# Graph attention with a residual layer norm: column norms through DRAM, residual rows written into PSUM

## The edit

The norms `cols` of a group are stored by SP's queue into a DRAM tensor, and two DMAs load them back, each graph's 64 rows of 8 values broadcast to 64 partitions (`spread`, in SBUF). VectorE reads them there. The two matmuls per group and VectorE's operations for them are gone. ScalarE copies the residual rows of tile 2 and of both halves of tile 3 of the second group into their PSUM banks (`seed`), and the out jobs accumulate on top of them; statistics and normalisation of tile 2 read the bank. VectorE's residual addition of tile 2, and the identity matmuls and high and low parts of tile 3, are gone.

```diff
+    SEEDED = {("out", 1, TILES - 2): 1, ("out", 1, TILES - 1, 0): 2, ("out", 1, TILES - 1, 1): 3}
+        cols_dram = nc.dram_tensor("cols_dram", [GROUPS, P, TILES * 2], F32).ap()
 ...
         def _(sp):
+            def spread_cols(g):
+                sp.wait_ge(cols_ready, g * 3 + 3)
+                sp.dma_start(cols_dram[g], cols[:, :, :].rearrange("p t w -> p (t w)")).then_inc(cols_stored, 16)
+                sp.wait_ge(cols_stored, g * 16 + 16)
+                if g > 0:
+                    sp.wait_ge(dist_ready, g)
+                    sp.wait_ge(lang_ready, g)
+                for a in range(2):
+                    rows_a = slice(a * N, (a + 1) * N)
+                    sp.dma_start(spread[rows_a, :, :, :].rearrange("p m t w -> p (m t w)"),
+                                 cols_dram[g, rows_a, :].rearrange("m c -> (m c)").partition_broadcast(N)
+                                 ).then_inc(spread_loaded, 16)
+            spread_cols(0)
+            spread_cols(1)
 ...
         def _(pe):
-            def residual(name):
-                take(name)
-                cols_ = columns_of(name)
-                ...
-                for n, part in enumerate((last_rows_hi, last_rows_lo)):
-                    pe.matmul(bank(name), ident_r[:, :], part[:, cols_], start=(n == 0), stop=False,
-                              skip_group_check=True)
             def out_job(name):
-                if not seeded:
+                if name in SEEDED:
+                    pe.wait_ge(seeded, SEEDED[name])
+                else:
                     take(name)
             def last_out_job():
                 pe.wait_ge(last_kT_ready, 1)
+                pe.wait_ge(seeded, SEEDED[name])
-            def spread(g):
-                pe.wait_ge(cols_d_ready, g * 2 + 2)
-                ...
-                for part in range(2):
-                    last = pe.matmul(aux[:, :], same_graph[:, :], cols_d[:, part].rearrange("p t w m -> p (t w m)"),
-                                     start=(part == 0), stop=(part == 1))
-            spread(0)
-            spread(1)
-            residual(("out", 1, 3, 0))
-            residual(("out", 1, 3, 1))
 ...
         def _(act):
+            def seed(name):
+                _, g, t = name[:3]
                 act.wait_ge(rows_loaded[g], 16)
+                act.wait_ge(ring_drained, job_in(slot_of(JOB[name]) - RING) + 1)
+                act.activation(bank(name), rows[g][:, t, columns_of(name)], ACT.Copy).then_inc(seeded, 1)
-            last_rows_part()
             normalise(1, 0)
+            seed(("out", 1, 2))
             v_part(("v", 1, 3, 0))
+            seed(("out", 1, 3, 0))
+            seed(("out", 1, 3, 1))
             hi(("v", 1, 3, 1), last_v[:, :])
             normalise(1, 1)
 ...
         def _(dve):
             def distances(g):
-                dve.wait_ge(spread_filled, g + 1)
+                dve.wait_ge(spread_loaded, g * 32 + 32)
                 dve.scalar_tensor_tensor(out=dist[:, :, :], in0=sym[:, :, GRAV, :], scalar=-2.0,
-                                         in1=spread_ps[:, :, GRAV, :], op0=ALU.mult,
+                                         in1=spread_by_tile[:, :, GRAV, :], op0=ALU.mult,
                                          op1=ALU.add).then_inc(dist_ready, 1)
-            columns(0)
-            columns(1)
-            last_rows_part()
-            residual(1, 2)
             statistics(1, 2)
```

More of the change, by code:

```diff
@@ L57, in adj_resnorm @@
         kT_ps = aux[:, :].rearrange("p (t n) -> p t n", n=P)
-        spread_ps = aux[:, :].rearrange("p (t w m) -> p t w m", w=2, m=N)
         gram_banks = gram[:, :, :, :].rearrange("p (b t) w n -> p b (t w n)", b=2)
@@ L74, in adj_resnorm @@
         v_hi, v_lo = w_hi[GRAV], w_lo[GRAV]
-        last_rows_hi, last_rows_lo = zT[LANG][:, 0, 0, :], zT[LANG][:, 0, 1, :]
         ripple = sb("ripple", [P, P, 2], F32R)
@@ L83, in adj_resnorm @@
         mask = sb("mask", [P, N])
-        same_graph = sb("same_graph", [P, P], F32R)
         scal = sb("scal", [P, 9])
@@ L104, in adj_resnorm @@
         cols = sb("cols", [P, TILES, 2])
-        cols_r = sb("cols_r", [P, 2, TILES, 2], F32R)
-        cols_d = sb("cols_d", [P, 2, TILES, 2, N], F32R)
+        spread = sb("spread", [P, N, TILES, 2])
         clamped = sb("clamped", [P, TILES])
@@ L120, in adj_resnorm @@
         last_v = sb("last_v", [P, D // 2])
+        spread_by_tile = spread[:, :, :, :].rearrange("p m t w -> p t w m")
         stats = sb("stats", [P, GROUPS * TILES, 2, 6])
@@ L141, in adj_resnorm @@
         ripple_ready = sem("ripple_ready")
-        last_rows_hi_ready = sem("last_rows_hi_ready")
-        last_rows_lo_ready = sem("last_rows_lo_ready")
+        seeded = sem("seeded")
         last_kT_ready = sem("last_kT_ready")
@@ L160, in adj_resnorm @@
         diag_ready = sem("diag_ready")
-        cols_r_ready = sem("cols_r_ready")
-        cols_d_ready = sem("cols_d_ready")
+        cols_stored = sem("cols_stored")
         clamp_ready = sem("clamp_ready")
@@ L165, in adj_resnorm @@
         norm_ready = sem("norm_ready")
-        spread_filled = sem("spread_filled")
+        spread_loaded = sem("spread_loaded")
         lang_ready = sem("lang_ready")
@@ L269, in _ @@
             pool.memset(ident[:, :], 0.0).then_inc(consts, 1)
-            pool.memset(same_graph[:, :].bitcast(F32), 0.0).then_inc(consts, 1)
             pool.memset(minus_half[:, :], -0.5).then_inc(consts, 1)
@@ L277, in _ @@
             pool.memset(kT_lo[:, :, :].bitcast(F32), 0.0).then_inc(consts, 1)
-            pool.wait_ge(consts, 9)
+            pool.wait_ge(consts, 8)
             pool.affine_select(out=ident[:, :], in_=ident[:, :], compare_op=ALU.not_equal, fill=1.0,
                                base=0, pattern=[[-1, P]], channel_multiplier=1).then_inc(consts, 1)
-            pool.wait_ge(own_ready, 4)
+            pool.wait_ge(own_ready, 2)
             pool.tensor_scalar(not_eye[:, :], ident_own[:, :], -1.0, 1.0, ALU.mult, ALU.add).then_inc(consts, 1)
-            pool.wait_ge(consts, 11)
+            pool.wait_ge(consts, 10)
             pool.wait_ge(small_loaded, 64)
@@ L294, in norms @@
                                    ALU.max).then_inc(clamp_ready, 1)
+                if g > 0:
+                    pool.wait_ge(cols_stored, g * 16)
                 pool.tensor_copy(cols[:, :, GRAV], norm2[:, :, GRAV]).then_inc(cols_ready, 1)
@@ L457, in v_job @@
                 last.then_inc(ring_filled, 1)
-            def residual(name):
-                take(name)
-                cols_ = columns_of(name)
-                pe.wait_ge(last_rows_hi_ready, 1)
-                pe.wait_ge(last_rows_lo_ready, 1)
-                for n, part in enumerate((last_rows_hi, last_rows_lo)):
-                    pe.matmul(bank(name), ident_r[:, :], part[:, cols_], start=(n == 0), stop=False,
-                              skip_group_check=True)
             def out_job(name):
                 _, g, t = name[:3]
-                seeded = (g, t) == LAST
                 cols_ = columns_of(name)
@@ L483, in out_job @@
                         pe.wait_ge(ring_drained, JOB[v_name] + 1)
-                    last = pe.matmul(bank(name), a[:, t, :], b[:, t, cols_], start=(n == 0 and not seeded),
-                                     stop=(n == 2), skip_group_check=seeded)
+                    last = pe.matmul(bank(name), a[:, t, :], b[:, t, cols_], start=(n == 0 and name not in SEEDED),
+                                     stop=(n == 2), skip_group_check=name in SEEDED)
                 last.then_inc(ring_filled, 1)
@@ L511, in cross_transposes @@
                 if g == 0:
-                    pe.wait_ge(own_ready, 5)
+                    pe.wait_ge(own_ready, 3)
                 pe.wait_ge(cross_copied, g * 4 + 4)
@@ L517, in cross_transposes, with k_transposes @@
                 last.then_inc(cross_transposed, 1)
-            def spread(g):
-                pe.wait_ge(cols_d_ready, g * 2 + 2)
+            def k_transposes(g):
                 if g > 0:
                     pe.wait_ge(kT_lo_ready, g * 2)
-                for part in range(2):
-                    last = pe.matmul(aux[:, :], same_graph[:, :], cols_d[:, part].rearrange("p t w m -> p (t w m)"),
-                                     start=(part == 0), stop=(part == 1))
-                last.then_inc(spread_filled, 1)
-            def k_transposes(g):
                 pe.wait_ge(k_hi_ready, g + 1)
@@ L634, in kT_part @@
                                        ACT.Copy).then_inc(ready, 1)
-            def last_rows_part():
-                g, t = LAST
+            def seed(name):
+                _, g, t = name[:3]
                 act.wait_ge(rows_loaded[g], 16)
-                act.wait_ge(gram_filled, (g * 2 + LANG) * 2 + 2)
-                act.activation(last_rows_hi, rows[g][:, t, :], ACT.Copy).then_inc(last_rows_hi_ready, 1)
+                act.wait_ge(ring_drained, job_in(slot_of(JOB[name]) - RING) + 1)
```

(23 more changed lines are left out.)

## The program it belongs to

```python
z_l = einsum('bnd,ed->bne', h, W_lang);  z_g = einsum('bnd,ed->bne', h, W_grav);  v = einsum('bnd,ed->bne', h, W_V)
zn  = z_l / max(norm(z_l), 1e-8)
A_l = max(einsum('bnd,bmd->bnm', zn, zn), 0) * not_eye
sq  = sum(z_g * z_g, axis=-1, keepdims=True)
d2  = max(sq + sq^T - 2 * einsum('bnd,bmd->bnm', z_g, z_g), 0)
A_g = exp(-d2 / (2 * sigma**2)) * not_eye
K   = w_l * row_stochastic(A_l * adj) + (1 - w_l) * row_stochastic(A_g * adj)
x   = layernorm(x + einsum('bnm,bmd->bnd', K, v) @ W_O^T)
```

## Where the time went without the edit

| | |
|---|---|
| median of 3 runs | 107.76 us (106.64 to 107.92) |
| profiled execution: its own time | 106.36 us |
| profiled execution: span, slowest core | 104.8 us (cores 104.0 to 104.8) |
| granted TensorE clock, cores | 0.984 to 0.999 |
| busy, share of the span | PE 98.5 us, 94%; PEld 80%; DVE 67%; ACT 44%; POOL 17% |
| chain that ended last, by engine | PE 89%, DVE 4%, issue 2%, ACT 1% |
| TensorE busy in the 40 slices | nine tenths from the second slice to the 38th, then 0 |
| DMA | slices 1 to 13 and 33 to 40, else about 0 |

### One profiled run, no edit

One profiled execution on the slowest core, in us unless ns is written; L12 is line 12 of the kernel. 1 busy time (PEld: TensorE's weight loads), 2 busy tenths in 40 slices (PEclk: granted clock), 3 DMA queues, 4 the chain that ended last, 5 costly groups with the idle time before them and its releaser, 6 DMA issues.

```text
span 104.8 us, 1742 instructions; the slowest of 8 cores (104.0 to 104.8 us)
## 1 busy us (share of the span) xinstructions
PE 98.5 (94%) x482; PEld 83.8 (80%) x482; DVE 70.3 (67%) x150; ACT 46.5 (44%) x91; POOL 18.1 (17%) x56
## 2 busy tenths in 40 slices
PE   5999999999999999999999999999999999999900
PEld 5988888888889988888888888888888888889800
DVE  1246797899671977859448753867377997667860
ACT  2622453986634842222272324711154146846360
POOL 6100003000001000074000000064000506733440
PEclk9999999999999999999999999999999999999996
DMA  1869999999718000000000000000000020250225
GB/s 44 235 175 299 331 301 303 286 259 339 247 59 348 3 0 0 6 0 0 0 0 0 0 0 6 0 3 0 0 0 0 0 86 17 75 221 11 100 101 199
DMA packets 6552, 10.62 MB, mean 101 GB/s; under 512 B 1040, under 2 KB 1808, under 8 KB 6544
## 3 DMA queue, kind: packets, MB, share of 16 engines
q1 hardware_dynamic: 6112, 10.13, 30.0%
q10 hardware_dynamic: 432, 0.39, 1.2%
HBM read 8.42 MB, written 2.10 MB: 100 GB/s over the span
## 4 chain that ended last, share of the span: by engine, by line
PE 89%; DVE 4%; issue 2%; ACT 1%; POOLq 1%; DVEq 0%; ACTq 0%
PE ring L373 21%; PE ring L455 18%; PE ring L356 10%; PE ring L392 9%; PE gram L504 7%; PE gram L373 5%; PE ring L484 3%; PE gram L367 3%; PE cross_T L373 3%; PE aux L373 3%; PE ring L421 3%; DVE stage L891 1%; DVE stats L895 1%; PE gram L363 1%; PE aux L525 1%
## 5 line engine op out<-in xcount | busy, mean ns | idle before, releaser
L770 DVE TENSOR_TENSOR w_lo<-ring,w_hi 128x512 fp32r<-128x512 f32 (+1 forms) x12 | 8.0, 668 | 7.9 <-ACT w_hi L599 7.7
L455 PE MATMUL ring<-w_hi,hT_hi 128*128 128x512 f32 (+1 forms) x36 | 13.3, 369 | 0.0
L455 PE MATMUL ring<-w_lo,hT_hi 128*128 128x512 f32 (+1 forms) x36 | 13.2, 367 | 0.0
L455 PE MATMUL ring<-w_hi,hT_lo 128*128 128x512 f32 (+1 forms) x36 | 13.2, 366 | 0.0
L599 ACT ACTIVATE w_hi<-ring 128x512 fp32r<-128x512 f32 (+1 forms) x12 | 6.9, 578 | 13.2 <-PE ring L455 8.5
L599 ACT ACTIVATE zT<-ring 128x512 fp32r<-128x512 f32 x12 | 7.2, 598 | 12.4 <-PE ring L373 10.4
L373 PE MATMUL ring<-hT_hi,w_hi 128*128 128x512 f32 x32 | 12.5, 392 | 0.0
L373 PE MATMUL ring<-hT_lo,w_hi 128*128 128x512 f32 x32 | 12.5, 390 | 0.0
L373 PE MATMUL ring<-hT_hi,w_lo 128*128 128x512 f32 x32 | 12.5, 390 | 0.0
L774 DVE TENSOR_TENSOR w_lo<-stage,w_hi 128x512 fp32r<-128x512 f32 x16 | 10.6, 685 | 1.5 <-ACT w_hi L591 1.5
L770 DVE TENSOR_TENSOR zT<-ring,zT 128x512 fp32r<-128x512 f32 x12 | 8.2, 690 | 1.4 <-ACT zT L599 1.3
(11 more groups left out here) (146 smaller groups left out, 194.8 us busy)
## 6 DMA issues: line engine op xcount, KB each, us to landing
stage<-x SPq DMA_DIRECT2D x2, 1024.0 KB, 10.3
stage<-xT SPq DMA_DIRECT2D x7, 256.0 KB, 9.0
out<-stage SPq DMA_DIRECT2D x7, 256.0 KB, 2.3
stage<-wT_grav SPq DMA_DIRECT2D x4, 256.0 KB, 8.5
stage<-w_v SPq DMA_DIRECT2D x4, 256.0 KB, 5.3
stage<-wT_o SPq DMA_DIRECT2D x4, 256.0 KB, 7.6
stage<-wT_lang SPq DMA_DIRECT2D x3, 256.0 KB, 7.8
stage<-xT SPq DMA_DIRECT2D x2, 128.0 KB, 2.6
```

What stands on the lines that cost most here:

```text
L455: last = pe.matmul(bank(name), a[g][:, c, tile], b[:, c, cols_], start=(c == 0 and n == 0), stop=(c == DC - 1 and n == 2))
L770: dve.tensor_tensor(dst, bank(name), hi_part.bitcast(F32), ALU.subtract).then_inc(ring_drained, 1)
```

## A guess before measuring

TensorE, busy for 94% of the span, was taken to bound the kernel. At its end -0.94 + 0.8 - 0.48 = -0.6 us gave a predicted 107.1 us, between 106.2 and 107.9.

## On the chip

The kernel now needs 0.9% more time.

| | before | after |
|---|---|---|
| median of 14 runs | 107.77 us (106.51 to 108.21) | 108.35 us (107.02 to 108.57) |
| ratio after to before | | 1.009, 95% interval 1.0046 to 1.0135 |
| profiled execution: its own time | 106.36 us | 107.02 us |
| profiled execution: span, slowest core | 104.8 us | 105.0 us |
| profiled execution: time outside that span | 1.56 us | 2.02 us |

A forecast was written before the change was run, and what follows sets the result against it.

The forecast's parts named there:

- The spreads are worth 0.94 us of TensorE's time: TensorE's stream: two spreads of two 512-column matmuls each go, 0.47 us per spread, 0.94 us saved.
- TensorE waits about 0.8 us for the first seed: Tile 2's output job: seed behind the normalisation ends at about 95.8, TensorE wants to start at 95.04; +0.8 us.
- The residual matmuls are worth 0.48 us more: End of TensorE's work: four residual matmuls begin at 98.10, the next starts at 98.58; removing them saves 0.48 us.
- The trip through DRAM ends just before the distances need it: First group: store and load, 2.6 us each, land at about 52.2, before VectorE comes to the distances at 52.57.
- The strongest way to slower: DRAM transfers take 4 us, first group's distances slip 2.5 us, TensorE stands still some 2 us: 108.5 us; slower 0.04.

The follow-up runs named there:

- the early seed: Kernel after with one line moved: ScalarE seeds tile 2 before writing the high part of v of that tile; 108.75 us beside 109.58, ratio 0.992.
- the trip alone: Kernel after with the seeds taken back, column norms still through DRAM, residual additions as before; 109.66 us beside 109.58, ratio 1.0004.

## Looking back

### Why the prediction was wrong

Forecast were 107.1 us, 0.6 us less than before, from three terms at the end of TensorE's work: -0.94 us for the removed spreads, +0.8 for a wait for the first seed, -0.48 for the removed residual matmuls. Measured were 108.35 us, 0.6 us more by the medians and 0.9% by the ratio (1.0046 to 1.0135).

The main cause that nothing was gained: ScalarE's seed of tile 2 stands behind the normalisation of tile 0, TensorE waits 0.83 us for it, and that gives back all that the removed spreads had saved, while the removed residual matmuls, the third term, saved nothing. With the spreads alone gone, the stretch from the first group's norms to the last normalisation shrank from 55.30 to 54.27 us; with the seeds alone it grew to 56.43; with both it was 55.34; with both and the seed moved ahead of ScalarE's copy of v of that tile, 54.27, and the whole kernel took 0.992 of before (0.9877 to 0.9964). That the kernel is slower and not even has other causes, which the forecast left out: 0.2 to 0.3 us that the trip through DRAM adds outside the cores' spans, and a slowest core that stands further above the others, which is not explained.

- "The spreads are worth 0.94 us of TensorE's time": right, 1.03 us were measured. Two times 0.47 are the matmuls; the other 0.09 came bit by bit behind the second spread, from somewhat shorter jobs, and isn't explained.
- "TensorE waits about 0.8 us for the first seed": right, 0.83 us of idle time; a little small as a term, since the last job starts 1.07 us later than with the early seed.
- "The residual matmuls are worth 0.48 us more": this is the step that failed. They take TensorE 0.48 us, but ran while the last job had to wait for ScalarE's copy of the last weights anyway. Without them that job starts 0.05 us earlier (51.88 against 51.93 us from the norms). As measured at the start of the last job the terms are -1.02 + 1.07 - 0.05 = 0.00 us: it starts 52.95 us from the norms before and after.
- "The trip through DRAM ends just before the distances need it": right where the trace was taken, with about 0.4 us to spare, though by two errors that cancelled: the loads could be issued 1.5 us after the store and not 2.6, and there were two, issued one after the other, of 3.0 us instead of 2.6. In further traces with the trip VectorE did wait for it, on 4 of the 40 cores looked at, by 0.27 to 0.42 us, which lengthened those cores' stretch by 0.15 to 0.3 us.
- "The strongest way to slower is a late trip, with TensorE standing still for some 2 us, which ends at 108.5 us": not seen. That the measured 108.35 us lies near this figure is chance, and the figure itself doesn't follow, since 2 us on top of 107.1 are 109.1.
- Left out altogether were costs that no row of the chain shows. The time between the slowest core's span and the execution's own time rose from 1.66 to 1.87 us when the trip was added to the kernel before with nobody reading it, and the kernel after has 1.89. And one core in eight sets the time: on the same chip the slowest core's span grew by 0.59 us while the median core's stayed (106.90 and 106.85). This growth is 0.33 us when the four executions of before from 110.34 us on, which had late cores, are counted too.

Whether late cores come from the change, and how, is open. Cores more than 1.2 us above the median were 25 of 112 in the 14 runs after. For the kernel before on that chip no spans of single cores are on record, but 8 of its 14 times were 107.76 us or more, as 12 of 14 were after, so it may have had many too. On the other two chips they were 11 of 80 with the trip alone, 4 of 32 with the seeds alone and 6 of 64 in the kernel after, against 3 of 144 and 7 of 184 in the kernel before beside them. The seeds alone change nothing in the first forty microseconds, and still had them in three of four executions, so they don't need the trip. On the late cores that were traced the first weights or rows land late, TensorE stands idle for 0.56 to 0.89 us after its warm-up, and its matmuls then run at half rate for 3.5 to 5 us; but other cores had such a gap, of up to 1.06 us, and ran on at full rate. With four more warm-up matmuls late cores were 2 of 80, but the median core took 0.25 us longer, and nothing was won.

The half rate is 0.43 us between starts of 512-column matmuls instead of 0.23, though the granted clock in the profile's row for that stretch reads 1.00. The Trainium skill, "TensorE: Matmul & The Clock Gate", section "Part 1: The HAM clock gate", gives 426.7 ns as the distance of such matmuls on a cold array, at 1.2 GHz, and 215.7 ns on a warm one; the trace agrees with the first and is 0.23 us for the second, so by that page the stretch ran at the lower level whatever the row says.

### What to carry to other kernels

Time taken from the limiting engine counts only up to the next wait: before a term is added to the sum, look whether the engine would have waited at that place anyway, as it did for the last weights. When work moves to an engine with time to spare, its place in that engine's list matters more than its length; a write that needs only old data belongs into an idle gap ahead of what depends on late results, and here one line moved shortened the stretch to the last normalisation by 1.07 us. On eight cores the slowest one sets the time, so compare the spread of core spans over many runs, and the time outside them, before a difference of half a per cent is put down to the place that was edited.

### What the runs showed of the hardware

VectorE's operations on the spread norms took longer when these came from SBUF than before, when they came from PSUM: 0.65 against 0.42 us for the distances and 0.64 against 0.41 for the product of norms and cosines, with the same number of elements. In SBUF neighbouring values that are read lie 8 floats, 32 bytes, apart; in PSUM they were contiguous. That SBUF itself isn't the reason is seen in the same trace: an operation of the same kind and size with both inputs in SBUF, read contiguously (`expd` and `mask`), took 0.42 us. From the groups of the trace after (busy us, mean ns of one, then idle before):

```profile
L830 DVE SCALAR_TENSOR_TENSOR dist<-sym,spread 128x256 f32<-128x256 f32 x2 | 1.3, 651 | 0.0
...
L840 DVE SCALAR_TENSOR_TENSOR att<-expd,mask 128x256 f32<-128x256 f32 x2 | 0.8, 416 | 1.1 <-ACT expd L616 1.1
```

The Trainium skill, "SBUF — State Buffer", section "Door 1: The DMA port swizzle", says that SBUF is read in 16-byte lines and that accesses which go to a new line each time pay a penalty; the rows fit that, though no run changed the layout alone. It cost nothing here.

A store of 4 KB to DRAM took 1.4 us from issue to landing, and the next load could be issued 1.49 us after it (47.62 and 49.11), less than the 2.6 us of a store of 128 KB in the page before, by which it had been priced; the two broadcast loads of 128 KB took 3.0 us, more than that.
